# One ScalarE function table for logarithm and exponential, loaded ahead of a fused graph loop

**Profile.** How to read it: one execution, slowest core, us unless ns; L and a number is a source line. 1 busy time by engine, 2 the same in 40 slices (tenths; PEclk the granted TensorE clock), 3 DMA queues, 4 the chain that set the end, 5 groups by cost and what they waited for, 6 DMA issues and landing times.

```text
span 2792.5 us, 37842 instructions
## 1 busy us (share of the span) xinstructions
PE 1612.7 (58%) x8385; PEld 1251.5 (45%) x8386; DVE 1420.8 (51%) x2981; ACT 1359.5 (49%) x2857; POOL 1514.5 (54%) x1622
## 2 busy tenths in 40 slices
PE   6266555665756556565666435555655556655666
PEld 4255544554645445464555323343443444433444
DVE  5165655665656556565665234343443444443455
ACT  3246877877887777788879601111111111111111
POOL 4665445544554554565440166666666666665662
PEclk9567888887888788888877557677776676776777
DMA  7544333433433433344331011122111111211211
GB/s 248 140 143 146 112 115 123 133 109 123 131 124 107 127 123 107 125 133 127 107 122 52 20 49 54 52 55 55 52 55 52 55 56 51 55 54 49 57 53 30
DMA packets 170560, 257.01 MB, mean 92 GB/s; under 512 B 77424, under 2 KB 123009, under 8 KB 169601
## 3 DMA queue, kind: packets, MB, share of 16 engines
q0 software_dynamic: 64160, 156.55, 19.2%
q1 hardware_dynamic: 105794, 99.14, 11.3%
q10 hardware_dynamic: 560, 0.82, 0.1%
HBM read 233.61 MB, written 22.74 MB: 92 GB/s over the span
## 4 chain that ended last, share of the span: by engine, by line
issue 28%; another core or an unknown queue 26%; DVE 21%; PE 10%; ACT 9%; DVEq 4%; DMA 1%; ACTq 0%; POOL 0%; POOLq 0%; SPq 0%
DVE arena L1434 4%; PE ps L1243 4%; PE ps L1230 3%; DVE arena L1488 3%; DVE arena L1572 3%; ACT L839 2%; ACT L840 2%; DVE arena L1581 2%; DVE xs L1493 1%; DVE arena L1483 1%; PE ps L1033 1%; DVEq L1601 1%; DVE arena L1436 1%; DVEq L1600 1%
## 5 line engine op out<-in xcount | busy, mean ns | idle before, releaser
L692 POOL DMA_INDIRECT arena<-kvq_tab,arena x784 | 744.1, 949 | 669.2 <-DVE arena L1488 253.1
L723 POOL DMA_INDIRECT arena<-y_tab,xs x784 | 742.2, 947 | 546.7 <-issue 364.3
L961 ACT ACTIVATE arena<-arena 128x512 f32<-128x512 f32 x224 | 119.2, 567 | 806.6 <-DVE arena L1581 481.5
L1243 PE MATMUL ps<-arena 128*128 128x128 f32 x1568 | 312.1, 339 | 275.2 <-issue 270.7
L1243 PEld LDWEIGHTS ps<-arena 128*128 128x128 f32 x1568 | 287.5, 249 | 408.2 <-issue 385.4
L1093 PE MATMUL ps<-arena 128*128 128x128 f32 x1582 | 273.4, 332 | 211.4 <-DVE arena L1434 190.9
L1434 DVE TENSOR_TENSOR arena<-ps,arena 128x512 f32<-128x512 f32 x224 | 138.8, 620 | 504.3 <-remote 459.2
L1093 PEld LDWEIGHTS ps<-arena 128*128 128x128 f32 x1582 | 250.9, 243 | 225.6 <-issue 225.3
L1230 PE MATMUL ps<-w1blk,eaT 113*128 x456 | 279.9, 695 | 69.9 <-issue 69.3
L1581 DVE TENSOR_TENSOR arena<-ps,arena 128x512 f32<-128x512 f32 x224 | 127.8, 616 | 341.4 <-remote 253.9
L1165 PE MATMUL ps<-arena 128*128 128x136 f32 x1568 | 211.5, 294 | 97.5 <-DVE arena L1488 74.2
(11 more groups left out here) (269 smaller groups left out, 2798.1 us busy)
## 6 DMA issues: line engine op xcount, KB each, us to landing
arena<-d SPq DMA_DIRECT2D x59, 897.0 KB
arena<-kvq_tab,arena POOLq DMA_INDIRECT x784
arena<-y_tab,xs POOLq DMA_INDIRECT x784
kvq_tab<-arena SPq DMA_DIRECT2D x7, 1344.0 KB, 7.0
y_tab<-xs SPq DMA_DIRECT2D x56, 128.0 KB
xs<-in_edge_attr_dram SPq DMA_DIRECT2D x60, 112.0 KB
arena<-kvq_tab SPq DMA_DIRECT2D x58, 64.0 KB
xs<-in_x_dram SPq DMA_DIRECT2D x56, 64.0 KB
```

The costliest lines, as they stand in the source:

```text
L692: g.indirect_dma_start(kv_s[:, r, t, :], None, kvq_tab.rearrange("n (a d) -> (n a) d", a=3), bass.IndirectOffsetOnAxis(ap=v3(idx, RING)[:, ...
L723: g.indirect_dma_start(yg_s[:, r, t, :], None, y_tab, bass.IndirectOffsetOnAxis(ap=v3(idx1, RING)[:, r, t:t + 1], axis=0)).then_inc(m_g[r] ...
L1243: last = mm(bank(6 + u)[:, 0:W], yg_s[:, r, t, :], hot1_s[:, u, t, :], start=(t == 0), stop=(t == G - 1))
```

**Starting point.**

| | before |
|---|---|
| median of 3 executions | 2797.42 us (2795.5 to 2812.96) |
| profiled execution: its own time, span | 2794.8 us, 2792.5 us |
| PE, DVE, ACT, POOL busy | 58%, 51%, 49%, 54% |
| ACT busy, 440 to 1390 us (first loop) | 765.95 of 950 us |
| DVE, PE, POOL busy, the same stretch | 575.37, 567.63, 494.01 us |
| ACT busy, 1450 to 2792 us (the second loop with the end of the first) | 303.03 of 1342 us |
| granted TensorE clock, whole span | 0.754 |
| `ACT_TABLE_LOAD` at L839, L840, L761, L983 | 168, 168, 1, 1 |

**Reference program.**

```python
scores = einsum('ehd,ehd->eh', q[dst], k[src]) / sqrt(DH)
m = segment_max(scores, dst);  ex = exp(scores - m[dst])
alpha = ex / (segment_sum(ex, dst)[dst] + 1e-09)
agg = segment_sum(alpha[:, :, None] * v[src], dst)
h1 = _layer_norm(X + agg.reshape(N, D) @ W0, ln1_g, ln1_b)
ff = relu(h1 @ fc1_w + fc1_b) @ fc2_w + fc2_b
x = _layernorm(x + _layer_norm(h1 + ff, ln2_g, ln2_b))     # end of layer 0
# layer 1: segment_sum(relu([x[src], edge_attr, req] @ W1 + b1) @ W2 + b2, dst), both halves of the edges,
# then relu(h @ Wu + bu), residual, layer norm
```

**Patch.** One line at the head of ScalarE's program: a table set that holds both the logarithm and the exponential is loaded there.

```diff
         @block.scalar
         def _(act):
             a = nc.scalar
+            a.preload_act_table_set("natural_log_exp_and_others")
             def load_marks(at, start, n):
```

**Outcome.** The kernel now needs 1.6% less time.

| | before | with one table |
|---|---|---|
| median of 14 executions | 2809.81 us (2787.90 to 2825.71) | 2782.87 us (2741.39 to 2794.93) |
| profiled execution: its own time, span | 2794.8 us, 2792.5 us | 2798.15 us, 2795.9 us |
| ACT busy | 1359.5 us (49%) | 925.3 us (33%) |

The medians of all 14 stand 1.0% apart. The ratio of 0.984 (95% interval 0.979 to 0.989), 1.6% faster, goes by executions within 1.5% of each kernel's fastest, which is all of the kernel before and fewer than half of the changed one, although the granted clock was 0.750 to 0.760 in every execution of the changed kernel; so the gain is 1.0% to 1.6%. The forecast was 2580 us. The profiled execution of the changed kernel took longer than its median, so the two traces are read for what happens inside a pass and not for the gain.

The account below looks back on a forecast made before the run. ScalarE was taken as the first loop's fullest engine, with the others waiting around it; 4.2 us saved a pass over about 52 passes, 218 us in all, gave 2580 us, range 2470 to 2660 us.

Parts of the forecast that it names:

- The count and the price of the loads: ScalarE, first loop: six table loads leave each pass, 336 in all at 1.283 us each, 431 us of ScalarE's time.
- waited 10 us in each pass: First loop, ahead of the first product of scores: VectorE idles 10 us a pass, 48 times, 397 us in all.
- hidden behind a variance: One of four loads ahead of the masks: its logarithm needs VectorE's variance at 1026.64, so removing it frees nothing.
- the reload of the destinations' line: First loop, at 1015.37: three loads bring it forward; if it sets the pass, a pass loses 3.85 us, 200 us in all.
- the transpose of a normalised block: TensorE, first loop, at 1017.25: two more loads bring it forward; if it sets the pass, 6.4 us a pass, 333 us.
- 4.2 us as taken: First loop: saving taken per pass, between reload and transpose cases, over about 52 full passes: 218 us in all.
- The strongest way to the other side: VectorE's remote releaser is a DMA-paced transfer; loads leave waiting time only, denser transfers collide with gathers: 2820 us; no separate chance.

**Why the prediction was wrong.**

The measured gain is 1.0% to 1.6% (27 us between the medians), where 218 us or 8% had been forecast.

**What was right.** The count and the price of the loads: 336 loads of 1.283 us went, ScalarE's busy time fell by 1359.5 - 925.3 = 434 us. The Trainium skill, "ScalarE: Activation LUTs", section "What ACT_TABLE_LOAD costs", measures about 1283 ns for a load, as the trace does, and a drain of about 1380 ns with it; here a load at 1003.80 followed directly on ScalarE's operation before it, took 1.28 us, and the logarithm started at 1005.09, so the measurement decides and no drain is added. It was also right that the first loop's VectorE waited 10 us in each pass and that the profile did not name its releaser. Of the four loads ahead of the destinations' masks it took one to be hidden behind a variance; after the change ScalarE waits 1.41 us for that variance.

**The step that failed.** The prediction took VectorE's release to come either behind the reload of the destinations' line or behind the transpose of a normalised block, both of which ScalarE paces, and read the distances of one pass, 5.94 and 4.06 us, as causes. So each pass was to lose 3.85 or 6.4 us, 4.2 us as taken. In the trace after the change the reload stood 10.18 us and the transpose 8.59 us ahead of the release (5.94 and 4.06 us before), and the pass still took 26.4 us. What kept its distance was the last of 11 gathers in a row, 3.33 us before and 3.32 us after. The kernel's text and the trace before already held the answer: ahead of that product VectorE waits for TensorE's queries, and their matmuls start at 1010.81 us, before the reload (1015.37) and before the transpose (1017.25), with VectorE's release at 1021.31. Nor did the clock play a part: the granted clock was 0.754 over both profiled executions.

**The main cause.** While GpSimd issues its indirect gathers of keys and values back to back, TensorE's completion signals come late, and VectorE, ScalarE and GpSimd itself wait for them until the run of gathers has ended. That is a hold of about 10 of 26.4 us in nearly every pass. The pass is a circle without ScalarE: 12.5 us from the first to the last of 11 gathers, 3.3 us to the release, 10.5 us of VectorE until GpSimd may go on, the same before and after. ScalarE only waits beside it, for 9.67 us where it had waited 3.21 us, so taking its loads away turned their time into waiting. In two kernels the 56 x 14 gathers of the first loop were replaced by plain transfers of the same bytes; they took 2511.5 us with the tables loaded automatically and 2352.3 us with a single table. The holds of the first loop were gone, where the kernel before has about 405 us of them from 290 to 1300 us, and the same one-line change was worth 159 us, 3.3 us in each pass. That this is near the 3.85 us that the prediction gave for the reload does not confirm it: with plain transfers and automatic tables it was TensorE's transpose that waited 6.00 us for ScalarE in each pass, which had been priced at 6.4 us, and other limits came up before all of that was gained.

**Where the small gain comes from.** When the last gather of the first loop is out, the loop runs empty, and there the loads were on the path: the tail took 92.7 us in place of 132.4 us, 39.7 us less. With gathers running, the pass got no faster, and on average slower: 26.3 us in place of 25.4 us, since 10 passes of the kernel before took only 21.2 to 24.7 us. In the two profiled executions this slowing (41.2 us) eats up the tail's 39.7 us. That the gain of the medians is what the tail leaves over in other executions is argued and not shown.

That the effect of a single table depends on where GpSimd stops was tested in two pairs. With one of GpSimd's waits moved to an earlier piece, the single table lost 38 us (2711.2 as against 2673.2 us), and the holds were typically 13.2 us long as against 3.2 us; part of this may be the granted clock, 0.77 as against 0.82 in the loop. With a pause behind the 7th gather that both kernels had to make, it won 38 us (2627.7 as against 2666.0 us). Both pairs agree with the reading that a faster ScalarE can lengthen GpSimd's runs; in the unaltered kernels it rests on the two traces.

**The strongest way to the other side.** The prediction named a transfer that ScalarE doesn't pace as the releaser, with 2820 us, and gave 5% together to within 1% or slower. It was right in that the loads came out of waiting time only. The releaser was TensorE's late signal, though, and not a transfer, and nothing collided: the gathers stayed 1.25 us apart. The range ended at 2660 us, though the profile left the releaser open: a range that takes this seriously runs up to the time of before.

**Left open.** What in the gather stream holds TensorE: GpSimd's work for an indirect transfer, the number of small transfers (64160 packets on the software queue as against 55200 with plain transfers), or their way through the chip. Nor is it shown whether TensorE's matmuls run late or only their signals do, as the ends of its rows are estimates. It is not TensorE alone: between 1018.8 and 1021.0 us in the kernel before, within a hold, SyncE's register instructions took 0.70 to 0.71 us each, and 0.02 to 0.27 us right after it. The second loop, which gathers 784 times too, shows like waits (in the changed kernel one of VectorE's products there has 322.2 us of idle time ahead of it, 254.7 us of that by an unnamed releaser); a change to it wasn't tried.

**What to carry to other kernels.**

A fixed distance between two events in one trace does not tell which causes which: when several engines that wait for different signals are let go within 0.1 us of each other, and the profile names none, look up in the kernel what each waits for, and what those signals have in common, before summing the savings of one engine. Here this was a hold that ends with the last of a row of gathers, and the same one-line change was worth at most 1.6% with it and 6.3% without it. It can pay to break up a gather stream: a pause of 2.7 us after seven gathers made the pass 3.5 us shorter (26.3 to 22.8 us).

**What the runs showed of the hardware.**

- While GpSimd issued 11 indirect gathers in a row (1.25 us each), TensorE's signals came 8 to 10 us late, 2.0 to 2.4 us after the end of the last gather in 38 of the 39 holds of the changed kernel between 290 and 1300 us. With plain transfers from the same queue (156.52 MB, 4 instructions for 14) no signal was held between 290 and 1300 us with automatic tables. Within a hold, TensorE could be seen to make one matmul per 1.4 us, where elsewhere it makes 28 in 3.48 us.
- While gathers ran, SyncE's register instructions were slow at times too, up to 1.4 us for one; with plain transfers and automatic tables none took over 0.5 us between 290 and 1100 us.
- The Trainium skill, "SBUF — State Buffer", section "SBUF: two separate sides", says that a DMA and a compute operation can't slow each other. These runs can't tell whether the data path kept to that, but TensorE's issue and signals did not stay free of the gather stream: about 392 us of holds between 290 and 1300 us with gathers in the first loop, and none in that loop without them, with the same compute work.
- A set loaded once ahead of the loop served Ln, Exp, Square, Relu, Copy and Identity through 56 chunks, and the automatic load for Sqrt still came, once (L984, 1.283 us).
